# Two decoder layers on eight cores: output weights ahead of Toeplitz weights, centred x for the mixture, first norms from column halves

**Profiler page.** One profiled execution on the slowest core, in us unless ns is written; L12 is line 12 of the kernel. 1 busy time (PEld: TensorE's weight loads), 2 busy tenths in 40 slices (PEclk: granted clock), 3 DMA queues, 4 the chain that ended last, 5 costly groups with the idle time before them and its releaser, 6 DMA issues.

```text
span 155.7 us, 2724 instructions; the slowest of 8 cores (150.0 to 155.7 us)
## 1 busy us (share of the span) xinstructions
PE 141.7 (91%) x1076; PEld 124.7 (80%) x1076; DVE 76.7 (49%) x186; ACT 67.6 (43%) x134; POOL 36.7 (24%) x39
## 2 busy tenths in 40 slices
PE   7899999899199997999999989988998999999990
PEld 7799999798189996699999976945677575899980
DVE  1003424304202667579976654369945854444513
ACT  3012433421703554799554551557973000842710
POOL 0000039900910359553000000079000510000000
PEclk9999999999858999999999999999999999999997
DMA  4799999999999999999999998000000000000000
GB/s 114 185 313 325 313 249 269 341 314 203 312 330 339 319 312 321 342 312 336 341 334 357 308 310 320 38 0 0 4 0 0 4 2 0 4 0 0 0 0 34
DMA packets 6747, 29.61 MB, mean 190 GB/s; under 512 B 720, under 2 KB 2256, under 8 KB 5584
## 3 DMA queue, kind: packets, MB, share of 16 engines
q1 hardware_dynamic: 6464, 29.32, 59.5%
q10 hardware_dynamic: 272, 0.13, 0.3%
HBM read 29.32 MB, written 0.13 MB: 189 GB/s over the span
## 4 chain that ended last, share of the span: by engine, by line
PE 61%; DMA 17%; SPq 9%; DVE 6%; ACT 3%; issue 2%; DVEq 0%
DMA wo<-w_out 17%; PE bank L1046 6%; PE bank L893 5%; PE bank L937 4%; PE bank L1007 4%; PE bank L1011 4%; PE bank L1014 4%; PE bank L1189 4%; PE bank L1240 3%; PE bank L1237 3%; PE bank L903 3%; PE bank L1104 2%; SPq L287 2%; PE bank L905 2%; PE bank L1246 2%
## 5 line engine op out<-in xcount | busy, mean ns | idle before, releaser
L864 PE MATMUL bank<-xT,ring 128*128 128x128 f32 x192 | 25.7, 295 | 1.2 <-DMA ring<-w_attn 1.2
L864 PEld LDWEIGHTS bank<-xT,ring 128*128 128x128 f32 x192 | 24.7, 210 | 2.0 <-DMA ring<-w_attn 1.9
L452 ACT ACT_TABLE_LOAD x10 | 12.8, 1283 | 1.4 <-PEq L1366 1.2
L893 PE MATMUL bank<-wo,work 128*128 128x256 f32 x32 | 9.3, 446 | 3.6 <-DMA wo<-w_out 3.6
L893 PEld LDWEIGHTS bank<-wo,work 128*128 128x128 f32 x32 | 7.0, 224 | 4.9 <-issue 3.7
L631 DVE COPY work<-bank 128x512 f32<-128x512 f32 x4 | 2.8, 692 | 15.3 <-PE bank L864 15.3
L720 DVE SCALAR_TENSOR_TENSOR work<-bank,rw,work 128x96 f32<-128x96 f32 x32 | 7.9, 309 | 4.6 <-PE bank L1014 3.8
L937 PE MATMUL bank<-cst 128*128 128x256 f32 x40 | 10.1, 382 | 0.0
L457 ACT ACTIVATE sd<-mv,eps 128x1 f32<-128x1 f32 x6 | 1.8, 294 | 18.8 <-DVE mv L613 18.8
L339 POOL TENSOR_TENSOR conv<-cT 128x256 f32<-128x256 f32 x8 | 4.6, 614 | 21.5 <-DMA cT<-ctx_t 21.5
L361 POOL TENSOR_TENSOR moe_lo<-ring,rounded 128x768 fp32r<-128x768 f32 (+1 forms) x3 | 7.0, 2357 | 9.5 <-ACT rounded L503 9.5
(11 more groups left out here) (178 smaller groups left out, 326.0 us busy)
## 6 DMA issues: line engine op xcount, KB each, us to landing
ring<-w_moe SPq DMA_DIRECT2D x8, 768.0 KB, 28.6
toep<-toep SPq DMA_DIRECT2D x2, 2048.0 KB, 26.2
down<-w_down SPq DMA_DIRECT2D x2, 1536.0 KB, 30.8
ring<-w_attn SPq DMA_DIRECT2D x5, 512.0 KB, 10.6
ring<-w_attn SPq DMA_DIRECT2D x2, 1024.0 KB, 16.6
wo<-w_out SPq DMA_DIRECT2D x4, 512.0 KB, 25.9
wo<-w_gu SPq DMA_DIRECT2D x1, 1536.0 KB, 31.6
wq<-w_attn SPq DMA_DIRECT2D x1, 1344.0 KB, 34.4
```

What stands on the lines that cost most here:

```text
L452: act.activation(spare[:, loads[0]:loads[0] + 1], eps[:], function)
L864: ins = pe.matmul(bank[:, w, h * S:(h + 1) * S], wqkv[:, g, w, h, k, :], xT[:, k, :], start=(k == 0), stop=(k == DK - 1))
L893: ins = pe.matmul(bank[:, 5, 0:D], VTc[:, g % 2, h * S:(h + 1) * S], wo0[:, HG * g + h, :], start=False, stop=(g == NG - 1 and h == HG - 1 ...
```

**Old kernel.**

| what | value |
| --- | --- |
| median of 3 runs | 157.13 us (157.05 to 168.82) |
| the profiled execution | 157.51 us |
| its span, slowest core (core 4) | 155.7 us; cores 150.0 to 155.7 us |
| mean granted TensorE clock of the cores | 0.972 (core 4) to 1.000 (cores 0 and 6) |
| busy: PE, DVE, ACT, POOL | 91%, 49%, 43%, 24% of the span |
| read from HBM | 29.32 MB, 189 GB/s over the span |

**Computes.**

```python
def _layernorm(x): m = mean(x); v = var(x); return (x - m) / sqrt(v + 1e-5)

x = _layernorm(x + attention(x, w_qkv, w_o))            # 16 heads of 128; values weighed by column sums of the probabilities
x = _layernorm(x + long_convolution(ctx, ctx, x, ssm_kernel, D))
#   kv = k_i * v_j for 16 heads (8x8 pairs); y = causal convolution along the tokens + kv * D; out_j = sum_i y_ij * x_i
x = _layernorm(x + mixture(x, gate, gate_up_proj, down_proj))
#   softmax of x @ gate, 4 of 32 experts, weights divided by their sum; u * silu(g), down projection
x = _layernorm(x + attention1(x)); x = _layernorm(x + long_convolution1(x)); x = _layernorm(x + gated_ffn_with_low_rank(x))
```

**Modification.**

- Weights: the output weights of groups 1 and 2 are loaded ahead of the Toeplitz weights, which now come in two halves, one ahead of the output weights of group 3 and one behind them.
- TensorE's order: `attn_out(2)` and `key_weights(3)` come before `conv0(0)`; the turn of the first norm is ahead of all of `conv0(2)`.
- The sums of the first two norms lie as two column halves in banks 5 and 7; statistics are taken of one half after the other.
- The second norm only subtracts the mean ahead of the mixture; square root and reciprocal follow beside it. The factor `rstd` enters in the two activations, in the router's weights, and on x itself before it is added to the down products.

```diff
-CONV0_BANKS = (6, 7, 1, 2)
+CONV0_BANKS = (6, 0, 1, 2)
+O0_BANKS = (5, 7)
@@ sync
+            def load_toep(half):
+                heads = slice(half * CH // 2, (half + 1) * CH // 2)
+                sp.dma_start(toep[:, heads, :], toep0[:, heads, :]).then_inc(toep0_in[half], 16)
...
             for g in range(NG):
                 if g == 1:
                     qk_then_v(3)
-                    sp.dma_start(toep[:], toep0).then_inc(toep0_in, 16)
+                if g == 3:
+                    load_toep(0)
                 heads = slice(g * HG, (g + 1) * HG)
                 sp.dma_start(wo0[:, heads, :], w_out0[:, heads, :]).then_inc(wo0_in[g], 16)
+            load_toep(1)
...
-            return ((0, 4), (7, 6), (7, 6), (6, 7), (7, 4))[n]
+            return ((3, 4), (3, 6), (7, 6), (6, 7), (7, 4))[n]
@@ gpsimd
-            pool.wait_ge(toep0_in, 16)
             for n in range(NC):
+                if n % (NC // 2) == 0:
+                    pool.wait_ge(toep0_in[2 * n // NC], 16)
@@ scalar
-            act.activation(e0[:], e0[:], ACT.Exp).then_inc(logit_exp, 1)
+            act.wait_ge(rstd_done, 1)
+            act.activation(e0[:], e0[:], ACT.Exp, scale=rstd[:]).then_inc(logit_exp, 1)
...
-                act.activation(SG[:, c % 3, 0:HC], bank[:, c % 2, 0:HC], ACT.Silu).then_inc(silu_done, 1)
+                act.activation(SG[:, c % 3, 0:HC], bank[:, c % 2, 0:HC], ACT.Silu, scale=rstd[:]).then_inc(silu_done, 1)
@@ vector
+            def statistics(summed, sides=None):
+                if sides is None:
+                    link(dve.bn_stats(st[:, 0, :], summed))
+                    return dve.bn_aggr(mv[:], st[:, 0, :])
+                for k in range(DK):
+                    dve.wait_ge(sides, k + 1)
+                    ins = dve.bn_stats(st[:, k, :], summed[k])
+                link(ins)
+                return dve.bn_aggr(mv[:], st[:])
...
+            def centre(summed, sides):
+                statistics(summed, sides).then_inc(ln_var, 1)
+                dve.wait_ge(ln_var, norms[0] + 1)
+                for k in range(DK):
+                    f = slice(k * P, (k + 1) * P)
+                    dve.tensor_scalar(xN[:, f], summed[k], mv[:, 0:1], None, ALU.subtract).then_inc(xn_done, 1)
+                invert_deviation().then_inc(rstd_done, 1)
...
-            norm(bank[:, 5, 0:D])
+            norm(halves_of(O0_BANKS), sides=out0_side)
...
-            norm(bank[:, 3, 0:D])
+            centre(halves_of(O0_BANKS), o0_psum)
...
+            dve.wait_ge(rstd_done, 1)
+            dve.tensor_tensor(r1[:], r1[:], rstd[:], ALU.mult)
...
+                if c == NM - 2:
+                    dve.wait_ge(xt_psum, 2 * DK)
+                    dve.tensor_scalar(xN[:], xN[:], rstd[:], None, ALU.mult).then_inc(x_scaled, 1)
@@ tensor: attn_out
-                for h in range(HG):
-                    ins = pe.matmul(bank[:, 5, 0:D], VTc[:, g % 2, h * S:(h + 1) * S], wo0[:, HG * g + h, :], start=False,
+                for k, b in enumerate(O0_BANKS):
+                    for h in range(HG):
+                        ins = pe.matmul(bank[:, b, 0:P], VTc[:, g % 2, h * S:(h + 1) * S], wo0[:, HG * g + h, k * P:(k + 1) * P],
...
@@ tensor: order
             attn_out(1)
+            attn_out(2)
+            key_weights(3)
             conv0(0)
-            key_weights(3)
-            attn_out(2)
             attn_out(3)
             conv0(1)
-            conv0_half(2, 0)
             turn(0)
-            conv0_half(2, 1).then_inc(conv0_done, 1)
+            conv0(2)
             conv0(3)
-            begin_with_x(3, 1)
-            keep_busy(5, 2)
+            halves_with_x(1)
+            pe.wait_ge(xt_done, DK)
+            keep_busy(3, 2)
             pe.wait_ge(o0_done, NC)
-            turn_back(3).then_inc(o0_psum, 1)
-            keep_busy(5, 4)
+            turn_back()
+            keep_busy(3, 4)
             turn(1)
...
             turn_hidden(NM - 1)
+            pe.wait_ge(x_scaled, 1)
             add_x(6, 2)
```

More of the change, by code:

```diff
@@ L123, in decoder_layers @@
         identb = sb("identb", [P, P], BF16)
-        st = sb("st", [P, 6])
+        st = sb("st", [P, DK, 6])
         mv = sb("mv", [P, 2])
@@ L222, in decoder_layers @@
         wo0_in = [sem(f"wo0_in{g}") for g in range(NG)]
-        toep0_in, toep1_in, wres_in, wq1_in = (sem(n) for n in ("toep0_in", "toep1_in", "wres_in", "wq1_in"))
+        toep0_in = [sem(f"toep0_in{i}") for i in range(2)]
+        toep1_in, wres_in, wq1_in = (sem(n) for n in ("toep1_in", "wres_in", "wq1_in"))
         moe_in = [sem(f"moe_in{n}") for n in range(NM)]
@@ L230, in decoder_layers @@
         eps_set, ln_var, ln_sd = sem("eps_set"), sem("ln_var"), sem("ln_sd")
+        rstd_done, x_scaled = sem("rstd_done"), sem("x_scaled")
         xn_done, xt_psum, xt_again, xt_done = (sem(n) for n in ("xn_done", "xt_psum", "xt_again", "xt_done"))
@@ L236, in decoder_layers @@
         csum_done, vc_done, out0_done, ones_set = (sem(n) for n in ("csum_done", "vc_done", "out0_done", "ones_set"))
+        out0_side = sem("out0_side")
         kv0_done, diag_done, skip_in_toep, conv0_done, y0_done = (
@@ L316, in _ @@
             sp.dma_start(cN[:], ctx_nat).then_inc(ctxn_in, 16)
-            sp.wait_ge(out0_done, NG)
+            sp.wait_ge(out0_side, DK)
             sp.dma_start(gu1, w_gu1).then_inc(gu1_in, 16)
@@ L608, in link, with halves_of, invert_deviation, norm @@
                 dve.wait_ge(dve_chain, chained[0])
-            def norm(summed, pieces=DK):
-                link(dve.bn_stats(st[:], summed))
-                dve.bn_aggr(mv[:], st[:]).then_inc(ln_var, 1)
+                return ins
+            def halves_of(banks):
+                return [bank[:, b, 0:P] for b in banks]
+            def statistics(summed, sides=None):
[7 more added lines that the diff above has]
+                return dve.bn_aggr(mv[:], st[:])
+            def invert_deviation():
                 norms[0] += 1
                 dve.wait_ge(ln_sd, norms[0])
-                link(dve.reciprocal(rstd[:], sd[:]))
+                return dve.reciprocal(rstd[:], sd[:])
+            def norm(summed, pieces=DK, sides=None):
+                statistics(summed, sides).then_inc(ln_var, 1)
+                link(invert_deviation())
                 for k in range(pieces):
                     f = slice(k * D // pieces, (k + 1) * D // pieces)
-                    dve.tensor_scalar(xN[:, f], summed[:, f], mv[:, 0:1], rstd[:], ALU.subtract, ALU.mult).then_inc(xn_done, 1)
+                    dve.tensor_scalar(xN[:, f], summed[k] if sides is not None else summed[:, f], mv[:, 0:1], rstd[:], ALU.subtract, ALU.mult).then_inc(xn_done, 1)
+            def centre(summed, sides):
+                statistics(summed, sides).then_inc(ln_var, 1)
+                dve.wait_ge(ln_var, norms[0] + 1)
[3 more added lines that the diff above has]
+                invert_deviation().then_inc(rstd_done, 1)
             dve.memset(ones, 1.0).then_inc(ones_set, 1)
@@ L663, in _ @@
             keep_rest(dve, 0)
-            dve.wait_ge(out0_done, NG)
-            norm(bank[:, 5, 0:D])
+            norm(halves_of(O0_BANKS), sides=out0_side)
             dve.wait_ge(xt_done, DK)
@@ L674, in _ @@
                 sum_gated(dve, n - 1).then_inc(o0_done, 1)
-            dve.wait_ge(o0_psum, 1)
-            norm(bank[:, 3, 0:D])
+            centre(halves_of(O0_BANKS), o0_psum)
             iota = cst[:, C_IOTA:C_IOTA + NE0]
@@ L891, in attn_out @@
                 pe.wait_ge(wo0_in[g], 16)
-                for h in range(HG):
-                    ins = pe.matmul(bank[:, 5, 0:D], VTc[:, g % 2, h * S:(h + 1) * S], wo0[:, HG * g + h, :], start=False,
-                                    stop=(g == NG - 1 and h == HG - 1), skip_group_check=True)
-                ins.then_inc(out0_done, 1)
+                for k, b in enumerate(O0_BANKS):
+                    for h in range(HG):
+                        ins = pe.matmul(bank[:, b, 0:P], VTc[:, g % 2, h * S:(h + 1) * S], wo0[:, HG * g + h, k * P:(k + 1) * P],
+                                        start=False, stop=(g == NG - 1 and h == HG - 1), skip_group_check=True)
+                    if g == NG - 1:
+                        ins.then_inc(out0_side, 1)
+                if g < NG - 1:
+                    ins.then_inc(out0_done, 1)
             def convolve(heads, o):
@@ L912, in conv0_half @@
                     pe.wait_ge(kv0_done, n + 1)
-                    if n >= 2:
-                        pe.wait_ge((k_evac, v_evac)[n - 2], NG)
+                    if n >= 1:
+                        pe.wait_ge((q_evac, k_evac, v_evac)[n - 1], NG)
                 first = n * CB + part * CB // 2
@@ L937, in keep_busy, with halves_with_x, turn_back @@
                     pe.matmul(bank[:, b, 0:D], ident, cst[:, 0:D], start=True, stop=True, skip_group_check=True)
[L939 to L943, removed]
+            def halves_with_x(n):
+                if n == 0:
+                    pe.wait_ge(x_in, 16)
```

(11 more changed lines are left out.)

**After the run.** The kernel now needs 2.0% more time.

The changed kernel takes 159.53 us (median of 10 runs), the kernel before 156.95 us in as many: a ratio of 1.0196, interval 1.0143 to 1.025. It is slower, by 2.0%; whether by more than 2% the interval leaves open. The profiled execution took 159.85 us and its slowest core, core 7, spans 158.0 us; the other cores span 152.0 to 157.8.

What follows compares the result with a forecast made beforehand. TensorE carries the kernel, but the weight stream sets the slowest core's pace around the change. Gains of 1.6 us give 155.5; an even chance of losing up to 2.5 us to half clock made it 156.4, range 153.8 to 158.6.

Steps and rivals of the forecast that it cites:

- first norm's square root: First norm on ScalarE: square root, at 53.94 before, comes 1.0 us earlier at most; gain put at 1.0 us.
- slow stretch of the clock: Convolutions three and four behind TensorE's new wait run at half clock, losing up to 2.5 us; as likely as not.
- square root to mixture, clock aside: Second norm: 0.5 us from square root and reciprocal leaving the path, perhaps 0.1 from half-wise statistics.
- The wait for output weights: TensorE's 3.58 us wait behind 2 MB of Toeplitz weights goes, with the slow stretch after it; attention ends near 47.
- The square root cannot gain more than 1.0 us: ScalarE rounds the second mixture chunk, landing at 51.41, until 52.90, before the first norm's square root; 1.0 us gain at most.
- The new wait of over 4 us: TensorE waits over 4 us at the first norm's turn; half clock then hits convolutions three and four, as likely as not.
- The low clock loses up to 2.5 us: Matmul pairs behind the wait take 0.74 us instead of 0.44; eight heads with two pairs lose up to 2.5 us.
- The stated slow case: Strongest way to the slow side: wait over 4 us, slow stretch also covers the turn back, time 159.0 us.
- Without a slow stretch: Whole kernel, if no new half clock follows the wait: the sum is -1.6 us, giving 155.5 us.
- Leaving square root and reciprocal off the second norm: Second norm: square root and reciprocal leave the path, 62.29 to 62.82, a gain of 0.5 us.
- the halves: Statistics of the norms taken by column halves give perhaps 0.1 us.
- Late scaling and the doubled weight loads: Scaling x before the last down products lies beside busy TensorE; the output product's doubled weight loads hardly count.

**Why the time rose by 2% and the prediction missed it.**

The prediction gave 156.4 us with a range up to 158.6, from 157.13 for the kernel before; 159.53 was measured, 2.0% over the 156.95 of the kernel before. The main cause of the outcome: the new order of loads ends attention long before the first mixture chunks land; the first norm still waits for them, because rounding a chunk stands ahead of its square root. So TensorE stands idle 5.19 us at the turn (its transposition of the normed x) on the slowest core, its granted clock falls from 1.00 to 0.50, and the convolutions behind it take 0.86 us a head in place of 0.45. With fillers, matmuls that compute nothing, put into that wait and nothing else altered, the clock stayed up, and the ratio to the kernel before came down from 1.0196 to 1.0058 (1.0022 to 1.0094). With the rounding put behind the norm instead, the square root came 0.6 us behind the end of attention, so it was the chunks that held it.

On the slowest cores, from start to first mixture matmul, the terms compare as follows (us, minus is a gain):

| term | forecast | measured |
| --- | --- | --- |
| first norm's square root | -1.0 | -0.77 |
| slow stretch of the clock | +2.5 at half a chance, 1.25 | +2.84 |
| square root to mixture, clock aside | -0.6 | +0.13 |

The last two rows part the measured 13.72 us, against 10.75 before, at the 10.88 us that the way took with the fillers.

- **The wait for output weights goes, attention ends near 47.** Right: the last output product ended at 47.24, with no idle time ahead of it.
- **The square root cannot gain more than 1.0 us, as ScalarE first rounds a chunk that lands at 51.41.** Right: the chunk landed at 51.56 and the square root moved from 53.94 to 53.17, 0.77 us.
- **The new wait of over 4 us puts the next convolutions into the slow clock: held "as likely as not".** This is the step that failed. The slowest core of the kernel before showed a wait of 3.58 us and a half clock behind it, and the new wait was worked out as longer than that; there was no row for a wait of such length at full clock. The other cores of the same trace pointed the same way: the half clock followed waits of 1.92, 2.02 and 3.16 us on three of them. Half a chance took half of the price out of the sum. On seven of the eight cores the clock fell, behind waits of 2.55 to 5.74 us; the one core that kept it had waited 2.07. On the slowest core it was 1.00 before the wait and 0.50 behind it. The Trainium skill, "TensorE: Matmul & The Clock Gate", section "What's actually happening", has a monitor halve the clock by how busy the engine has been, from 2.4 to 1.2 GHz; the trace agrees with these two levels.
- **The low clock loses up to 2.5 us.** A little small. Between square root and first mixture matmul the slowest core took 13.72 us, and the same code at full clock 10.88, so the price was 2.84. The slow stretch reached nearly all eight heads, one every 0.86 us in place of 0.45. The working does not give its own figure, though: eight heads with two pairs that each lose 0.3 us would be 4.8, and the step from head to head gives 3.3. Nor is 156.4 the mean of 155.5 and 158.0, which is 156.75. Neither slip makes up the miss. The stated slow case, 159.0, came near 159.53 without a sum behind it.
- **Without a slow stretch the kernel gains 1.6 us.** Wrong as well. With the clock kept by fillers the ratio was 1.0058, a loss. The sum lacked a term: before, half of the third convolution ran ahead of the turn, on four cores in time that TensorE had to spare; now eight heads in place of six run behind it. At full clock the way from the square root to the turn back is 7.33 us on the changed kernel; before it was 6.43 on those four cores and 6.92 on the other four, the slowest among them. So the two heads cost 0.9 us where TensorE had waited for the turn and 0.4 on the slowest core. The shorter second norm gives back 0.3: to the mixture it is 10.88 us, and 10.2 and 10.75 before.
- **Leaving square root and reciprocal off the second norm gives 0.5 us, the halves 0.1.** In the changed kernel the time from the turn back of the convolution's result to the first mixture matmul fell from 3.83 to 3.45 us, 0.38 in all. With both old orders and the new norms it was 3.82, nothing, and the kernel's ratio 0.9991 (0.9942 to 1.004): VectorE's cast of the turned x then ran into a pass of GpSimd and ended 0.14 us behind it. In the kernel before the cast already ended 0.15 us behind that pass. The gain had been read from the norm's rows without looking at who else ran.
- **Late scaling and the doubled weight loads hardly count.** Right: from the first mixture matmul to the end it was 91.0 us before and 91.1 after, and two groups of the output product took 3.62 us at full clock before and 3.74 after.

Which part of the change did it: with the new loads and TensorE's old order the ratio was 1.0155, with both old orders 0.9991. Where the 0.6% lie that the fillers do not give back stays open. The two heads moved behind the turn are a part, and the fillers that run on too long on cores whose chunks land early may be another; how the two share it was not measured.

**What to carry to other kernels.**

A wait that is taken away moves to the next thing that gates; before counting the gain, look for what else the same engine queue waits for, here a square root behind the rounding of a chunk that arrives later. For TensorE a wait has a price beyond its length: where the trace shows one wait with a half clock behind it, expect the same of every wait at least as long, and take the time of the matmuls that follow from rows at the low clock (here 0.86 us in place of 0.45). Look at all cores, not only at the slowest: here the others showed the half clock behind waits of 1.92 us and up. Filling it with real work is the cure only if the wait does not come back further down, as it did when the turn was put behind all convolutions (3.06 us ahead of the turn back).

**What the runs showed of the hardware.**

- The half clock followed waits of very different length. In the eight profiles of this case, from 8 us on, each of the twelve waits of 3.16 us or more was followed by it within 4 us. So were some short ones: 1.33 us ahead of the turn on core 2 with the new order of loads and TensorE's old order (0.54 from 49.5 to 53.0), 1.92 and 2.02 us on cores 2 and 5 of the kernel before, 2.55 and 2.66 us on cores 3 and 0 of the changed kernel (0.57 in the stretch 50 to 54), and 2.74 us ahead of the mixture where the rounding was put behind the norm (0.50 in 62 to 66). Others of the same length were not: 2.07 us on core 5 of the changed kernel, 2.43 on core 1 of the kernel before, and 3.06 us ahead of the turn back on core 5 where the first turn was put behind all convolutions (1.00 behind each). The length of the last wait alone does not decide.
- A VectorE cast of 128x256 from SBUF to SBUF took 0.29 us with GpSimd idle, and 3.23 us when it began 3.08 us before the end of a GpSimd pass (56.93, pass to 60.01). With both old orders, of the loads and on TensorE, it took 0.70 and ended 0.14 us behind the pass. Not every VectorE instruction is held so: two sums over the convolution took 1.28 us within the pass of 60.35 to 65.57 on core 7 of the changed kernel, and 1.39 outside of that pass. The Trainium skill, "SBUF — State Buffer", section "🔬 SBUF: two separate sides", describes a port pair shared by GpSimd and certain VectorE operations, which one instruction holds to its end while the other is fully blocked; the cast's numbers agree with that. Putting the roundings behind the norm brought the cast 3 us before the end of the pass.
- The landing of one and the same chunk differed by more than 4 us between cores of one execution (chunk 1 at 47.5 to 51.6 us in the changed kernel's profile), with the same bytes ahead of it. The slowest core of the changed kernel is the one where it lands last, and so it is in the kernel before (51.41 on core 4).
